# A convolution block with a routed feed-forward layer: its last images combined in other pieces, one subtraction cut in four, and the warm-up moved

**Trace summary.** The page is one execution under the profiler, slowest core; times in us unless marked ns, Lnnn a source line. Parts: engine busy times, 40 slices in busy tenths (PEclk is TensorE's granted clock), DMA queues, the critical chain, the costliest instruction groups (busy, mean ns, idle before and its releaser), DMA issues.

```text
span 608.2 us, 13344 instructions
## 1 busy us (share of the span) xinstructions
PE 550.9 (91%) x4013; PEld 469.3 (77%) x4014; DVE 459.8 (76%) x1384; ACT 379.3 (62%) x1047; POOL 433.4 (71%) x443
## 2 busy tenths in 40 slices
PE   7899998888898887766799999999999999999992
PEld 6555555555555555556799999999999999999991
DVE  4489999999999999968466666667686767677763
ACT  2256565555555555441577777777777777777760
POOL 4006777777777777777777777777777777777775
PEclk8999999999999998988799999999999999999996
DMA  6799111111111111111953333363655546463767
GB/s 164 211 316 324 50 54 50 48 53 48 53 53 53 48 52 49 54 54 50 225 158 100 107 107 104 100 208 100 186 168 170 186 148 202 135 223 100 245 210 266
DMA packets 50787, 79.56 MB, mean 131 GB/s; under 512 B 13408, under 2 KB 34656, under 8 KB 50624
## 3 DMA queue, kind: packets, MB, share of 16 engines
q1 hardware_dynamic: 36384, 51.24, 28.7%
q0 software_dynamic: 13504, 27.88, 13.6%
q10 hardware_dynamic: 864, 0.00, 0.1%
HBM read 40.69 MB, written 38.41 MB: 130 GB/s over the span
## 4 chain that ended last, share of the span: by engine, by line
PE 58%; DVE 28%; issue 7%; ACT 3%; POOL 1%; DMA 1%; DVEq 1%; POOLq 0%; SPq 0%; ACTq 0%
PE pair L1228 27%; PE pair L1238 16%; DVE acc_x L732 9%; PE pair L1221 4%; PE pair L1116 4%; ACT h L555 3%; DVE mk L749 3%; PE pair L1107 3%; DVE idx L779 2%; DVE mk L739 2%; DVE top L775 1%; DVE xpad L716 1%; PE pair L1208 1%; POOL result L506 1%; DVE acc_x L756 1%
## 5 line engine op out<-in xcount | busy, mean ns | idle before, releaser
L490 POOL DMA_INDIRECT sent<-rows,slot x192 | 193.4, 1007 | 99.2 <-issue 55.1
L506 POOL DMA_INDIRECT result<-yb,acc_x x154 | 154.9, 1006 | 46.9 <-issue 46.3
L1031 DVE TENSOR_TENSOR acc_x<-xpad,pair 128x512 f32<-128x512 f32 x113 | 77.7, 688 | 88.5 <-ACT xpad L655 86.2
L1228 PE MATMUL pair<-xT_hi,wup_hi 128*128 128x256 f32 x452 | 137.6, 304 | 0.0
L1228 PE MATMUL pair<-xT_hi,wup_lo 128*128 128x256 f32 x452 | 128.3, 284 | 0.0
L1228 PE MATMUL pair<-xT_lo,wup_hi 128*128 128x256 f32 x452 | 128.3, 284 | 0.0
L1107 PE MATMUL pair<-xpad,tap_diag 128*128 128x392 f32 x320 | 115.1, 507 | 13.8 <-DVE xpad L716 13.8
L1238 PE MATMUL pair<-wo_sb,acc_x 128*128 x904 | 119.0, 274 | 0.6 <-DVE acc_x L1031 0.6
L1238 PEld LDWEIGHTS pair<-wo_sb,acc_x 128*128 128x128 f32 x904 | 110.3, 191 | 0.8 <-issue 0.8
L1107 PEld LDWEIGHTS pair<-xpad,tap_diag 128*128 128x128 f32 x320 | 59.0, 192 | 60.1 <-DVE xpad L716 22.8
L655 ACT ACTIVATE xpad<-pair 128x512 f32<-128x512 f32 x113 | 67.5, 597 | 56.2 <-PE pair L1228 53.3
(11 more groups left out here) (195 smaller groups left out, 820.8 us busy)
## 6 DMA issues: line engine op xcount, KB each, us to landing
rows<-result SPq DMA_DIRECT2D x14, 768.0 KB
acc_x<-sent SPq DMA_DIRECT2D x77, 130.0 KB, 2.1
xres<-in_x SPq DMA_DIRECT2D x16, 392.0 KB, 3.7
out_x<-h SPq DMA_DIRECT2D x7, 768.0 KB
padrow<-sent SPq DMA_DIRECT2D x36, 130.0 KB, 2.1
w<-in_L_ffn_w SPq DMA_DIRECT2D x2, 2048.0 KB, 12.6
sent<-rows,slot POOLq DMA_INDIRECT x192
result<-yb,acc_x POOLq DMA_INDIRECT x154, 2.5
```

What stands on the lines that cost most here:

```text
L490: g.indirect_dma_start(out=sent, out_offset=bass.IndirectOffsetOnAxis(ap=to[:, t, c:c + 1], axis=0), in_=from_[:, t, c, :], in_offset=None ...
L506: g.indirect_dma_start(out=result, out_offset=bass.IndirectOffsetOnAxis(ap=xd[v][:, h, P + 1:P + 2].bitcast(I32), axis=0), in_=yb[v][:, h, ...
L1031: v.tensor_tensor(hh[:, (u - 1) % 2, :], sg[:, (u - 1) % 2, :], upP[(u - 1) % 2][:, 1, :], ALU.mult).then_inc(h_done, 1)
L1228: ins = t_.matmul(upP[k][:, c // 2, c % 2 * PAIR:(c % 2 + 1) * PAIR], wp[:, k, chunk], xp[:, k, :, :].rearrange("p h n -> p (h n)"), start ...
```

**Starting point.**

- median of 3 executions: 607.17 us (605.42 to 607.89)
- the profiled execution's own time: 609.94 us
- its span in the profile: 608.2 us
- TensorE (PE) busy: 550.9 us, 91% of the span
- VectorE (DVE) busy: 459.8 us, 76%
- GpSimd (POOL) busy: 433.4 us, 71%
- ScalarE (ACT) busy: 379.3 us, 62%
- chain that ended last: PE 58%, DVE 28%, issue 7%, ACT 3%

**Computes.**

```python
x = x + conv_ref(_ln_c(x), ...)       # depthwise 3x3, batch norm, relu, prune; pointwise 1x1, batch norm, relu, prune
t = _to_tokens(x)                     # 16 * 784 tokens of 128 channels
t = t + ffn_ref(_ln_t(t), wg, w0, w1, wo)
x = _from_tokens(t, x)

def ffn_ref(x, wg, w0, w1, wo):       # 16 experts, hidden 256
    top_vals, top_idx = jax.lax.top_k(x @ wg, 2)
    top_w = softmax(top_vals)
    ...
    for e in range(16):
        h = silu(x @ w0[e]) * (x @ w1[e])
        out = out + dense_w[..., e:e + 1] * (h @ wo[e])
```

**Modification.**

- The subtraction that makes `wup_lo` (VectorE, once for every pair) is made by four instructions of 128 columns where it was one of 512.
- In the last round of the loop the three chunks of images 10 and 11 are combined at slots 0, 1 and 2, where it was 0, 2 and 4.
- Behind the loop, images 12 and 13 are transposed and added as two whole images of 768 columns, each into its own PSUM buffer, where it was three chunks of 512 columns through one buffer.
- Image 15 is summed, transposed, added and stored in two halves. The sum of the rest pixels moves ahead of the addition of image 14.
- The rest pixels' loads and their store are issued by ScalarE.
- At the start, `ones_bf` is set first on VectorE, and TensorE's filler multiplications read it: 26 ahead of the first image (before: 18, which read `before` and waited for GpSimd), and then 14 where it was 8.

```diff
@@ sync
             for u in range(SLOTS):
                 sp.wait_ge(y_out[u], last[u])
-            for k in range(TOP):
-                sp.dma_start(yre[:, k, :, :], result[k * TOKENS + MAIN:k * TOKENS + TOKENS, :]
-                             .rearrange("(t p) d -> p t d", p=P)).then_inc(rest_in, 16)
+            sp.sem_inc(real_done, 1)
             fetch_rows(last_yin[1], (BATCH - 1) * MAIN_ROWS, 1, last_in[1])
 
             store(GROUPS - 2)
             sp.wait_ge(rest_done, 1)
             sp.dma_start(ov[:, BATCH - 2, 0:MAIN_ROWS], last_ob[0]).then_inc(last_stored, 16)
-            sp.wait_ge(rest_done, 2)
-            sp.dma_start(ov[:, :, MAIN_ROWS:], obr.rearrange("p (b n) -> p b n", n=REST)).then_inc(last_stored, 16)
             sp.wait_ge(rest_done, 3)
-            sp.dma_start(ov[:, BATCH - 1, 0:MAIN_ROWS], last_ob[1]).then_inc(last_stored, 16)
+            sp.dma_start(ov[:, BATCH - 1, 0:HALF_MAIN], last_ob[1][:, 0:HALF_MAIN]).then_inc(last_stored, 16)
+            sp.wait_ge(rest_done, 4)
+            sp.dma_start(ov[:, BATCH - 1, HALF_MAIN:MAIN_ROWS], last_ob[1][:, HALF_MAIN:]).then_inc(last_stored, 16)
...
@@ scalar, behind the loop
+            act.wait_ge(real_done, 1)
+            for k in range(TOP):
+                act.dma_start(yre[:, k, :, :], result[k * TOKENS + MAIN:k * TOKENS + TOKENS, :]
+                              .rearrange("(t p) d -> p t d", p=P)).then_inc(rest_in, 16)
+            act.wait_ge(rest_done, 2)
+            act.dma_start(out.rearrange("b c h w -> c b (h w)")[:, :, MAIN_ROWS:],
+                          obr.rearrange("p (b n) -> p b n", n=REST)).then_inc(last_stored, 16)
@@ vector
+            v.memset(ones_bf[:, :], 1.0).then_inc(ones_set, 1)
             v.memset(eps[:, 0:1], EPS_C).then_inc(dve_set, 1)
...
-            v.memset(ones_bf[:, :], 1.0).then_inc(dve_set, 1)
...
             def combine(m, u, loop):
 
-                if u in (0, 2, 4) and (loop or m >= 1):
+                if not loop and m == GROUPS - 2 and u < 3:
+                    add_chunk(m - 1, u, loop)
+                elif (loop or 1 <= m < GROUPS - 2) and u in (0, 2, 4):
                     add_chunk(m - 1, u // 2, loop)
...
                     dve.wait_ge(whi_done, s + 1)
-                    v.tensor_tensor(wup_lo[:, u % 2, :], w01[:, bass.ds(expert[u], 1), :, :]
-                                    .rearrange("p o a m -> p (o a m)"), wup_hi[:, u % 2, :].bitcast(F32), ALU.subtract)
+                    weights = w01[:, bass.ds(expert[u], 1), :, :].rearrange("p o a m -> p (o a m)")
+                    for k in range(4):
+                        part = slice(k * P, (k + 1) * P)
+                        v.tensor_tensor(wup_lo[:, u % 2, part], weights[:, part], wup_hi[:, u % 2, part].bitcast(F32),
+                                        ALU.subtract)
...
-            for c in range(3):
-                add_chunk(GROUPS - 2, c, False)
+            dve.wait_ge(stored, 16 * (GROUPS - 2))
+            for i in range(GROUP):
+                dve.wait_ge(yT_done, 3 * (GROUPS - 2) + 1 + i)
+                v.tensor_tensor(ob[:, i, :], groupP7[i], xres[:, BATCH - 4 + i, 0:MAIN_ROWS], ALU.add
+                                ).then_inc(o_done, 1 + i)
             dve.wait_ge(last_in[0], 16 * TOP)
             v.tensor_tensor(last_ysum[0], last_yin[0][:, 0, :, :], last_yin[0][:, 1, :, :], ALU.add).then_inc(rsum_done, 1)
+            dve.wait_ge(rest_in, 16 * TOP)
+            v.tensor_tensor(yrs, yre[:, 0, :, :], yre[:, 1, :, :], ALU.add).then_inc(rsum_done, 1)
             dve.wait_ge(rT_done, 1)
             v.tensor_tensor(last_ob[0], groupP7[0], xres[:, BATCH - 2, 0:MAIN_ROWS], ALU.add).then_inc(rest_done, 1)
-            dve.wait_ge(rest_in, 16 * TOP)
-            v.tensor_tensor(yrs, yre[:, 0, :, :], yre[:, 1, :, :], ALU.add).then_inc(rsum_done, 1)
             dve.wait_ge(last_in[1], 16 * TOP)
-            v.tensor_tensor(last_ysum[1], last_yin[1][:, 0, :, :], last_yin[1][:, 1, :, :], ALU.add).then_inc(rsum_done, 1)
+            for t in (0, TPI // 2):
+                part = slice(t, t + TPI // 2)
+                v.tensor_tensor(last_ysum[1][:, part, :], last_yin[1][:, 0, part, :], last_yin[1][:, 1, part, :], ALU.add
+                                ).then_inc(rsum_done, 1)
...
-            dve.wait_ge(rT_done, 3)
-            v.tensor_tensor(last_ob[1], groupP7[1], xres[:, BATCH - 1, 0:MAIN_ROWS], ALU.add).then_inc(rest_done, 1)
+            for n, part in enumerate((slice(0, HALF_MAIN), slice(HALF_MAIN, MAIN_ROWS))):
+                dve.wait_ge(rT_done, 3 + n)
+                v.tensor_tensor(last_ob[1][:, part], pair[2][:, n, 0:HALF_MAIN], xres[:, BATCH - 1, part], ALU.add
+                                ).then_inc(rest_done, 1)
@@ tensor
-                    t_.matmul(pair[at][:, 0, 0:P], before[:, :], before[:, :], start=True, stop=True)
-
+                    t_.matmul(pair[at][:, 0, 0:P], ones_bf[:, :], ones_bf[:, :], start=True, stop=True)
+
+            pe.wait_ge(ones_set, 1)
+            keep_busy(26)
             pe.wait_ge(pool_set, 5)
-            keep_busy(18)
             pe.wait_ge(dve_set, 5)
...
                 if not loop and s == 0:
-                    keep_busy(8)
+                    keep_busy(14)
...
-            for c in range(3):
-                chunk(GROUPS - 2, c, False)
-            last_image(0, 1)
+            for i in range(GROUP):
+                pe.wait_ge(ysum_done, 2 * (GROUPS - 2) + 1 + i)
+                for t in range(TPI):
+                    ins = t_.transpose(groupP7[i][:, t * P:(t + 1) * P], ysum[:, i, t, :], ident[:, :])
+                ins.then_inc(yT_done, 1)
+            pe.wait_ge(o_done, 3 * (GROUPS - 2) + 1)
+            last_image(0, 1, 0, TPI)
...
-            last_image(1, 3)
+            last_image(1, 3, 0, TPI // 2)
+            last_image(1, 4, TPI // 2, TPI)
```

More of the change, by code:

```diff
@@ L50 @@
 MAIN_ROWS = TPI * P
+HALF_MAIN = MAIN_ROWS // 2
 NEXT_TO_LAST = ((BATCH - 1) * TOP * MAIN_ROWS + EXPERTS * (PAIR - 1)) // PAIR
@@ L248, in block_kernel @@
             "rest_in", "rsum_done", "rT_done", "rest_done", "last_stored")]
+        real_done = sem("real_done")
         last_in = sems("last_in", GROUP)
-        early_pe, early_step, used_early = [sem(s) for s in ("early_pe", "early_step", "used_early")]
+        early_pe, early_step, used_early, ones_set = [sem(s) for s in ("early_pe", "early_step", "used_early", "ones_set")]
         block = ctx.enter_context(nc.Block())
@@ L442, in _ @@
             sp.wait_ge(stored, 16 * (GROUPS - 1))
-            sp.wait_ge(last_stored, 16 * 3)
+            sp.wait_ge(last_stored, 16 * 4)
         @block.gpsimd
@@ L599, in step @@
                 if not loop and s == 2:
-                    act.wait_ge(dve_set, 9)
+                    act.wait_ge(dve_set, 8)
                 if at := image_at(s, p, 2, loop):
@@ L1155, in step @@
                 if not loop and s == 0:
-                    keep_busy(8)
+                    keep_busy(14)
                 if not loop and s == 1:
-                    pe.wait_ge(dve_set, 8)
+                    pe.wait_ge(dve_set, 7)
                     pe.wait_ge(act_set, 4)
@@ L1211, in combine @@
             def combine(m, u, loop):
-                if u in (0, 2, 4) and (loop or m >= 1):
+                if not loop and m == GROUPS - 2 and u < 3:
+                    chunk(m - 1, u, loop)
+                elif (loop or 1 <= m < GROUPS - 2) and u in (0, 2, 4):
                     chunk(m - 1, u // 2, loop)
@@ L1243, in _, with last_image @@
             over_pairs(pe, pair_step, lambda g, loop: load_table(mybir.EngineType.PE, 2, g, loop))
-            def last_image(i, n):
+            def last_image(i, n, first, last):
                 pe.wait_ge(rsum_done, n)
-                for t in range(TPI):
-                    ins = t_.transpose(groupP7[i][:, t * P:(t + 1) * P], last_ysum[i][:, t, :], ident[:, :])
-                ins.then_inc(rT_done, 1)
-            for c in range(3):
-                chunk(GROUPS - 2, c, False)
-            last_image(0, 1)
+                for t in range(first, last):
+                    to = groupP7[0][:, t * P:(t + 1) * P] if i == 0 else pair[2][:, t // 3, t % 3 * P:(t % 3 + 1) * P]
+                    ins = t_.transpose(to, last_ysum[i][:, t, :], ident[:, :])
+                ins.then_inc(rT_done, 1)
+            for i in range(GROUP):
+                pe.wait_ge(ysum_done, 2 * (GROUPS - 2) + 1 + i)
+                for t in range(TPI):
+                    ins = t_.transpose(groupP7[i][:, t * P:(t + 1) * P], ysum[:, i, t, :], ident[:, :])
+                ins.then_inc(yT_done, 1)
+            pe.wait_ge(o_done, 3 * (GROUPS - 2) + 1)
+            last_image(0, 1, 0, TPI)
+            pe.wait_ge(o_done, 3 * (GROUPS - 2) + 3)
             pe.wait_ge(rsum_done, 2)
```

**Outcome.** The edit hardly moved the run time (-0.38%).

| | before | after |
|---|---|---|
| median of 11 executions each | 606.35 us (605.41 to 609.08) | 604.34 us (603.49 to 605.19) |
| ratio after to before | | 0.9962, 95% interval 0.9949 to 0.9976 |
| the profiled execution's own time, and its span | 609.94 us, 608.2 us | 605.04 us, 603.3 us |

The time fell by 0.38%, or about 2.3 us; the two medians are 2.0 us apart, as the ratio is not that of the medians. The profiled execution of before was among the longest of its kind, so the two spans, 4.9 us apart, overstate the change; what follows uses the ratios for sizes and the traces for causes.

A forecast was written before the change was run, and what follows sets the result against it. The prediction took two paths at the end, VectorE's last addition to the last store and GpSimd's last scatter, to bound the kernel. From 607.17 us it took 3 us (end) and 0.5 us (warm-up), giving 603.7 us, range 600.8 to 607.0.

The forecast's parts named there:

- The end: Behind the loop: two whole images save 1.7 us, halves of image 15 about 1 us; with earlier fetches about 3 us.
- The scatters and the pieces: Over the loop, shorter subtractions let GpSimd in between them: up to 7 us over some 226 scatters, 4 us counted.
- the two paths: At the end, VectorE's last addition to the last store (602.88 us) and GpSimd's last scatter (602.68 us) finish together.
- GpSimd's path: At the end, GpSimd's last scatter starts at 602.68 us, long after the last pair's products, and must come earlier.
- TensorE stays busy: In the loop over pairs, TensorE stays busy: four subtractions take 0.86 us, one 0.68 us; VectorE's idle time exceeds 0.2 us.
- The warm-up: At the start, the earlier warm-up gives an estimated 0.5 us.
- The strongest way to the other side: In the loop, four back-to-back subtractions block GpSimd longer; last scatter some 1.4 us later, time 608.5 us; chance 0.06 for slower.

**Why the sum came out near the measured time, although several of its steps were wrong.**

The kernel got 0.38% faster, 2.3 us by the ratio (0.9962; the medians are 606.35 and 604.34 us), because two parts shortened it by about 2.0 us each and the third lengthened it by about 1.4 us. Each part was put in and taken out in all combinations with the others: the warm-up changed the ratio by -0.0033 in the mean, the rearranged end by -0.0032, and the subtraction in four pieces by +0.0022. The prediction was 603.7 us, from 607.17 us less 3 us at the end and 0.5 us at the start, with the pieces free. That the number came out 0.6 us from the measured one is in part luck: the forgotten cost of the pieces and the warm-up's small size cancelled, and the three executions from which it started had a median 0.8 us above that of all eleven. Its fall of 3.5 us was half as large again as the measured one. The time lies in its range, but the outcome that it held likeliest, faster with 0.56, did not come: a change of 0.38% counts as the same, to which it gave 0.38.

**The end (right in kind, the size too large).** The prediction gave the new order of the last images 3 us. From the start of the last pair's last product with `wup_lo` to the end of VectorE's last addition it took 13.69 to 14.35 us in the four traces with the old end and 11.03 to 11.70 us in the four with the new one, means of 13.95 and 11.36 us: 2.6 us. In the time it was worth 1.1 to 3.3 us, 2.0 us in the mean. The traces show the reasons that the prediction named: the store that held SyncE's queue came at 582.64 us where it was 588.67 us, and the additions of images 12 and 13 ended at 593.74 us where they ended at 596.27 us.

**The scatters and the pieces (the gain right, the need for it not).** The prediction counted on 4 us of shorter scatters from the pieces. Scatters that start beneath the single subtraction took 7.7 and 8.7 us more in all, in two traces, than at their usual 0.97 us, and beneath the pieces 1.4 us; those beneath the sums of rows took 3.2 us more where it had been 1.0 to 1.2 us. That leaves 4 to 5 us over the loop. But the prediction also took GpSimd to be behind in this kernel, with its last scatter at 602.68 us, so that a shorter end alone would not do. The traces don't bear that out. With one subtraction in three other kernels that scatter started at 596.26 to 597.27 us. From the first scatter's start to the last one's it took 296.0 to 298.2 us with one subtraction and 296.8 to 297.7 us with four pieces: what the scatters gained became idle time of GpSimd (69 to 70 us with one subtraction, 74 to 76 us with four pieces), which agrees with TensorE's longer loop.

What made the profiled execution of before late lies ahead of the loop. Its 192 scatters of the first stage took 250.6 us from the first one's start to the last one's, and 245.8 to 247.4 us in the other seven traces; its first scatter to `result` started 12.1 us behind the first pair's first product, and 8.6 to 9.5 us in the others. In a usual pair it could not make that up: an undisturbed scatter takes 0.97 us with 0.30 us idle before it, so two for each pair take 2.54 us, as long as a usual pair takes TensorE. Nor did the two paths finish together there: the span ended 5.3 us behind VectorE's last addition, and 3.2 us in the three traces with the old end in which SyncE waited for the store last, so GpSimd's path was about 2 us longer.

Whether the pieces are needed with the new end stays undecided. With one subtraction, GpSimd ended last in one trace (598.24 us, and SyncE waited 3.3 us for its scatters) and VectorE in the other (597.87 us against 597.23 us); in neither of the two comparisons did the pieces make the kernel faster.

**TensorE stays busy (wrong; this is the step that failed).** The prediction let the pieces cost nothing, since VectorE idles longer than 0.2 us in a usual pair. They cost TensorE about 1.9 us over the loop: from the first pair's first product to the last pair's last one it took 295.57 to 295.76 us in the four traces with one subtraction, 297.23 to 298.36 us in the four with pieces, and 1.90 us more in the kernel after than in the one that differs from it only in the pieces. The pair that counts is not the usual one: at the end of a round VectorE sums an image in each of two pairs in a row, and there TensorE's transposes start right behind VectorE's last subtraction already with one piece. The 0.2 us more of the pieces pass straight on to TensorE, and such a pair takes 2.83 us where it took 2.62 to 2.67 us. An average of idle time hid that. With the pieces alone the kernel was 2.6 us slower (ratio 1.0043).

**The warm-up (mis-sized).** The new warm-up sets the fillers' operand first and has 26 and 14 fillers where there were 18 and 8. The prediction gave it 0.5 us; it was worth 1.6 to 2.7 us by the four pairs of runs. In the traces the start of the first convolution follows the granted clock in the first 16 us. Windows of four microseconds over the start, before and then after (us, busy time of PE, PEld, DVE, ACT and POOL with the instructions of each, PEclk, DMA share, GB/s):

```profile
8.00:12.00 4.00, 3.16 (x33) 3.06 (x34) 2.07 (x11) 2.13 (x8) 0.00 (x0) 0.86 0.76 249
12.00:16.00 4.00, 4.00 (x20) 2.98 (x19) 2.01 (x8) 0.62 (x1) 0.00 (x0) 0.71 0.77 210
```

```profile
8.00:12.00 4.00, 3.43 (x44) 3.33 (x44) 2.55 (x12) 1.63 (x7) 0.00 (x0) 1.00 0.78 252
12.00:16.00 4.00, 4.00 (x13) 2.29 (x13) 1.53 (x8) 1.53 (x2) 0.00 (x0) 1.00 0.74 203
```

Before, the granted clock falls from 1.00 (2.4 GHz) to 0.50 (1.2 GHz) at 10.9 us, while TensorE idles for 0.57 us until the first image's statistics come, and it rises again at 14.3 us; after, it stays full in these windows, and eight transposes there take 0.89 us where they took 1.57 us. Timeline of these, before and then after:

```profile
11.10 1.57 PE L1097 MATMUL pair<-ident,rs 98*128 98x98 f32 x8 [0.57 <-DVE rs L703]
```

```profile
10.60 0.89 PE L1119 MATMUL pair<-ident,rs 98*128 98x98 f32 x8 [0.57 <-DVE rs L711]
```

Over the eight kernels' traces the mean clock of the first 16 us was 1.00 in four, with the first convolution at 12.86 to 13.53 us, and 0.83 to 0.89 in the other four, with 14.54 to 16.18 us. The old warm-up had the full clock in one trace of four, the new one in three of four. So the new one doesn't ensure the early start; that it makes it likelier agrees with the times, but four traces of each are too few to show it. The Trainium skill, "TensorE: Matmul & The Clock Gate", section "What's actually happening", says that the array is throttled by default, that activity releases it, and that the moment of the switch varies from one execution to the next; the two outcomes of one and the same warm-up, a fall between 10.4 and 11.4 us or none, agree with the last. The first two are not tested here.

**The strongest way to the other side** was that pieces issued back to back never let GpSimd in and block it for longer. It did not happen: 70 scatters started beneath the pieces and only 18 of them took over 1.00 us, at a cost of 1.4 us.

**What stays open:** the kernel after without the pieces measured 0.7 us less than with them, which the intervals don't separate; how often the old and the new warm-up hold the clock was not counted; and why the first stage's scatters took longer in the profiled execution of before, and in how many executions they do, is not known.

**What to carry to other kernels.**

An engine's slack is read from the pair of steps in which it has most to do, here the rounds' ends with two sums in a row: there VectorE had none, and 0.2 us at each made up most of the 1.9 us that the loop lost. Where two paths end together, price a change on both: cutting an instruction so that another engine gets in shortened GpSimd's scatters by 4 to 5 us in all and lengthened TensorE's loop by 1.9 us, and the kernel gained nothing by it. That an engine is late in one profiled execution doesn't show that the kernel makes it so: here that execution was among the longest, and GpSimd's delay came mostly from another stage than the one that was changed. A sum that comes out near the measured time isn't shown by that; here a forgotten cost and an undersized gain cancelled.

**What the hardware showed that was not expected.**

In the loop (309 to 582 us of the trace of before) GpSimd's indirect transfers were lengthened only beneath VectorE instructions with both inputs in SBUF: 25 of the 39 that started beneath one took over 1.00 us, and of 169 others, beneath instructions with an input in PSUM or beneath none, not one did. The Trainium skill, "SBUF — State Buffer", section "Who interferes with whom", says that a VectorE instruction with two SBUF inputs contends with a GpSimd instruction that reads SBUF, and that one with at most one SBUF input (outside the modes that use both ports) doesn't; these counts agree with both.

The early clock differs between executions of one warm-up: with the old one it stayed full in one trace of four. A kernel's times may spread with it, which no run shows, as one execution of each kernel was traced: with the old warm-up, the new end and one subtraction, executions ran from 603.61 to 608.50 us, and the profiled one, at 603.83 us, kept the full clock over the first 16 us.
